# Rank rows of a conditioned projection made by 30 small products, with the transfer in four pieces and GpSimd's splits moved

**Trace summary.** The page is one execution under the profiler, slowest core; times in us unless marked ns, Lnnn a source line. Parts: engine busy times, 40 slices in busy tenths (PEclk is TensorE's granted clock), DMA queues, the critical chain, the costliest instruction groups (busy, mean ns, idle before and its releaser), DMA issues.

```text
span 282.9 us, 4415 instructions
## 1 busy us (share of the span) xinstructions
PE 244.7 (86%) x1546; PEld 181.5 (64%) x1546; DVE 205.9 (73%) x364; ACT 174.9 (62%) x348; POOL 107.1 (38%) x79
## 2 busy tenths in 40 slices
PE   7684989899986989999960876899899999999993
PEld 2372544455563758888640876787588888888882
DVE  5099897787866788766798999959756665566564
ACT  1034646556556758999716435667577888778881
POOL 5088000000000048584469787400284484473110
PEclk9756899999999799999996678999999999999999
DMA  7823100000000039401004000000294211000001
GB/s 172 282 76 111 41 0 2 3 0 2 2 2 0 0 78 386 138 16 58 0 12 140 0 0 1 2 0 2 56 370 173 74 20 58 0 0 3 0 0 74
DMA packets 5059, 16.67 MB, mean 59 GB/s; under 512 B 589, under 2 KB 589, under 8 KB 4973
## 3 DMA queue, kind: packets, MB, share of 16 engines
q1 hardware_dynamic: 5038, 16.40, 18.2%
HBM read 15.81 MB, written 0.59 MB: 58 GB/s over the span
## 4 chain that ended last, share of the span: by engine, by line
PE 68%; DVE 17%; ACT 7%; issue 4%; DMA 3%; DVEq 0%
PE bank L307 67%; DMA early<-in_cond_pack 3%; ACT probs L664 3%; DVE early L1156 2%; DVE g_lo L1116 1%; ACT g_hi L664 1%; DVE val L1165 1%; DVE negm L969 1%; DVE total L1186 1%; ACT bank L664 1%; DVE bank L1171 1%; DVE cbs L1125 1%; ACT early L664 1%; ACT val L664 1%; DVE urep L960 1%
## 5 line engine op out<-in xcount | busy, mean ns | idle before, releaser
L1116 DVE TENSOR_TENSOR g_lo<-bank,g_hi 128x512 fp32r<-128x512 f32 x96 | 66.1, 690 | 40.1 <-ACT bank L664 38.4
L1269 POOL TENSOR_TENSOR x<-x,weighted 128x512 f32<-128x512 f32 x26 | 33.6, 1291 | 65.3 <-DVE weighted L1103 33.8
L664 ACT ACTIVATE g_hi<-bank 128x512 fp32r<-128x512 f32 x64 | 38.3, 598 | 18.8 <-PE bank L307 18.7
L307 PE MATMUL bank<-g_hi,w_hi 128*128 128x512 f32 x96 | 38.6, 402 | 3.7 <-DVE g_lo L1116 3.0
L307 PE MATMUL bank<-mo_hi,w_hi 128*128 128x512 f32 x96 | 38.6, 402 | 0.4 <-DVE mo_lo L944 0.4
L664 ACT ACTIVATE bank<-bank 128x512 f32<-128x512 f32 x64 | 38.0, 594 | 0.0
L307 PE MATMUL bank<-g_hi,w_lo 128*128 128x512 f32 x96 | 37.9, 395 | 0.0
L307 PE MATMUL bank<-g_lo,w_hi 128*128 128x512 f32 x96 | 37.9, 395 | 0.0
L307 PE MATMUL bank<-mo_hi,w_lo 128*128 128x512 f32 x96 | 37.7, 392 | 0.0
L307 PE MATMUL bank<-mo_lo,w_hi 128*128 128x512 f32 x96 | 37.7, 392 | 0.0
L1269 POOL TENSOR_TENSOR x<-xhs,weighted 128x512 f32<-128x512 f32 x2 | 2.6, 1291 | 74.9 <-DVE weighted L1100 74.9
(11 more groups left out here) (161 smaller groups left out, 416.8 us busy)
## 6 DMA issues: line engine op xcount, KB each, us to landing
raw<-in_w_layer SPq DMA_DIRECT2D x8, 512.0 KB, 3.6
probs<-comb_rows SPq DMA_DIRECT2D x7, 512.0 KB, 5.2
val<-comb_rows SPq DMA_DIRECT2D x6, 512.0 KB, 8.0
raw<-in_w_layer SPq DMA_DIRECT2D x8, 256.0 KB, 2.7
early<-in_cond_pack SPq DMA_DIRECT2D x1, 1145.6 KB
xT<-in_x_t SPq DMA_DIRECT2D x1, 512.0 KB, 10.3
out_t<-x SPq DMA_DIRECT2D x2, 256.0 KB, 2.0
const<-in_const_pack SPq DMA_DIRECT2D x1, 469.0 KB, 11.0
```

The costliest lines, as they stand in the source:

```text
L307: return nc.tensor.matmul(dst, lhs, rhs, start=start, stop=stop, **kw)
L664: return nc.scalar.activation(dst, src, func, **kw)
L1116: v.tensor_tensor(g_lo[:, c % 3, :], bank[1 + c % 3][:], g_hi[:, c % 3, :].bitcast(F32), ALU.subtract).then_inc(lo_done, 1)
L1269: p.tensor_tensor(x1[:, tokens], before[:, tokens], weighted[:, j % 2, :], ALU.add).then_inc(acc_done, 1)
```

**Timings so far.**

| what | value |
|---|---|
| median of three runs | 287.89 us |
| profiled execution, its own time | 284.71 us |
| its span | 282.9 us |
| TensorE matmul busy (PE) | 244.7 us, 86% |
| VectorE busy (DVE) | 205.9 us, 73% |
| ScalarE busy (ACT) | 174.9 us, 62% |
| GpSimd busy (POOL) | 107.1 us, 38% |
| granted TensorE clock, mean | 0.934 |

**Task.**

```python
def _L0_cond_ref(x, mu, W_dec, b_dec, V):          # mu: 8 x 64, K = 30 ranks
    U = (mu @ W_dec + b_dec).reshape(B, IN_DIM + 1, K)
    param = jnp.einsum('bik,kj->bij', U, V)
    return jnp.einsum('bsd,bde->bse', x, param[:, :-1, :]) + param[:, -1, :][:, None, :]
...
x = x + _L0_ffn_ref(_L0_cond_ref(x, cond_512, ...), ...)     # attention and 8 experts
x = x + _L1_ffn_ref(_L1_cond_ref(x, cond_512, ...), ...)     # the same kind of block again
```

**Patch.** The decoder weights lie by rank (30 x 128 columns instead of 32 x 128), and come in four transfers, each with a semaphore of its own. Each rank is one product with 128 columns of weights and 8 of conditions, which gives U of that rank with the dimension on the partitions. One copy per engine (16 ranks by VectorE, 14 by ScalarE) spreads it into `urep`. x is loaded ahead of the projection pack, and the projection's own product stands behind the first half of the products with x. On VectorE, `vst`'s subtractions and `ident16` stand behind `wst`, and GpSimd's weight splits wait for them.

```diff
-COND_AT, COND_W = columns(("cond", ROWS), ("ubias", 128), ("kaff", D), ("oaff", D), ("wdec", ROWS * D))
+COND_AT, COND_W = columns(("cond", ROWS), ("ubias", 128), ("kaff", D), ("oaff", D), ("wdec", RANK * D))
+U_PIECES = (0, 8, 16, 23, RANK)
+U_SPLIT = 16
...
-        def u_copy(blk, n):
-
-            return (urep[:, :, blk, :].rearrange("p b (c k) -> p b c k", c=4)[:, :, :, 4 * n:4 * n + 4],
-                    view(bank[4 + n], 0, [[1, BATCH], [32, 4], [128, 4]]))
...
+        def u_copy(n):
+
+            a, b = ((0, U_SPLIT), (U_SPLIT, RANK))[n]
+            return (urep[:, :, :, a:b], view(bank[4 + n], 0, [[1, BATCH], [0, 4], [BATCH, b - a]]))
...
-            sp.dma_start(condp, cond_pack[:]).then_inc(ld_cond, 16)
+            for n in range(len(U_PIECES) - 1):
+                at = COND_AT["wdec"][0]
+                cols = slice(at + D * U_PIECES[n] if n else 0, at + D * U_PIECES[n + 1])
+                sp.dma_start(condp[:, cols], cond_pack[:, cols]).then_inc(ld_cond[n], 16)
+            sp.dma_start(xT[:], x_t[:]).then_inc(ld_x, 16)
             sp.dma_start(projp[:], proj_pack[:]).then_inc(ld_proj, 16)
-            sp.dma_start(xT[:], x_t[:]).then_inc(ld_x, 16)
...
-            pe.wait_ge(ld_cond, 16)
+            cond = CP("cond")[:, 0:BATCH]
             a = COND_AT["wdec"][0]
-            for n in range(2):
-                for c in range(4):
-                    m = mm(bank[1 + n][32 * c:32 * c + 32, :], CP("cond"),
-                           condp[:, a + D * (8 * c + 4 * n):a + D * (8 * c + 4 * n + 4)], tile_position=(0, 32 * c))
+            for n in range(len(U_PIECES) - 1):
+                pe.wait_ge(ld_cond[n], 16)
+                for r in range(U_PIECES[n], U_PIECES[n + 1]):
+                    m = mm(bank[4 + r // U_SPLIT][:, BATCH * (r % U_SPLIT):BATCH * (r % U_SPLIT + 1)],
+                           condp[:, a + D * r:a + D * (r + 1)], cond)
                 m.then_inc(u_mm, 1)
-
-            cond = CP("cond")[:, 0:BATCH]
-            mm(bank[0][:, 0:8], CP("ubias"), cond)
-            mm(bank[0][:, 8:16], CP("kaff"), cond)
-            mm(bank[0][:, 16:24], CP("oaff"), cond).then_inc(style_mm, 1)
-
-            pe.wait_ge(ld_proj, 16)
-            mm(bank[3][:, 0:QKV], PP("vt"), PP("w")).then_inc(wstack_mm, 1)
-
-            pe.wait_ge(u_rows, 2)
-            for k in range(8):
-                nc.tensor.transpose(bank[4 + k // 4][:, 128 * (k % 4):128 * (k % 4 + 1)],
-                                    urows[:, 128 * k:128 * (k + 1)], PP("ident")).then_inc(u_tr, 1)
+                if n == 0:
+                    mm(bank[0][:, 0:8], CP("ubias"), cond)
+                    mm(bank[0][:, 8:16], CP("kaff"), cond)
+                    mm(bank[0][:, 16:24], CP("oaff"), cond).then_inc(style_mm, 1)
...
-            for b in range(BATCH):
-                m = mm(bank[1 + b // PER_HALF][:, SEQ * (b % PER_HALF):SEQ * (b % PER_HALF + 1)],
-                       urep[:, b, :, :].rearrange("p a b -> p (a b)"), xT[:, SEQ * b:SEQ * (b + 1)])
-                if b % PER_HALF == PER_HALF - 1:
-                    m.then_inc(t_mm, 1)
+            for half in range(HALVES):
+                for b in range(half * PER_HALF, (half + 1) * PER_HALF):
+                    m = mm(bank[1 + half][:, SEQ * (b % PER_HALF):SEQ * (b % PER_HALF + 1)],
+                           urep[:, b, :, :].rearrange("p a b -> p (a b)"), xT[:, SEQ * b:SEQ * (b + 1)])
+                m.then_inc(t_mm, 1)
+                if half == 0:
+                    pe.wait_ge(ld_proj, 16)
+                    mm(bank[3][:, 0:QKV], PP("vt"), PP("w")).then_inc(wstack_mm, 1)
...
-            act.wait_ge(u_mm, 2)
-            activate(urows[:, 512:1024], bank[2][:], ACT.Copy).then_inc(u_rows, 1)
-            act.wait_ge(u_tr, 8)
-            for blk in range(4):
-                ins = activate(*u_copy(blk, 1), ACT.Copy)
-            ins.then_inc(u_copied, 1)
+            act.wait_ge(u_mm, len(U_PIECES) - 1)
+            act.wait_ge(urep_clear, 1)
+            activate(*u_copy(1), ACT.Copy).then_inc(u_copied, 1)
...
+            v.memset(urep[:, :, :, RANK:ROWS], 0.0).then_inc(urep_clear, 1)
...
-            dve.wait_ge(u_mm, 1)
-            v.tensor_copy(urows[:, 0:512], bank[1][:]).then_inc(u_rows, 1)
-
-            dve.wait_ge(ld_proj, 16)
-            dve.wait_ge(wstack_mm, 1)
-            link(v.tensor_tensor(wfull[:], bank[3][:, 0:QKV], PP("bias"), ALU.add))
-            v.tensor_copy(ident16[:], PP("ident"))
-            dve.wait_ge(u_tr, 8)
-            for blk in range(4):
-                ins = v.tensor_copy(*u_copy(blk, 0))
-            ins.then_inc(u_done, 1)
             dve.wait_ge(style_mm, 1)
...
-            v.tensor_copy(wc[:], wfull[:])
+            dve.wait_ge(u_mm, 1 + U_PIECES[1:].index(U_SPLIT))
+            v.tensor_copy(*u_copy(0)).then_inc(u_done, 1)
+
+            dve.wait_ge(ld_proj, 16)
             link(v.tensor_copy(vst[:], PP("vrep")))
+            dve.wait_ge(wstack_mm, 1)
+            link(v.tensor_tensor(wfull[:], bank[3][:, 0:QKV], PP("bias"), ALU.add))
+            link(v.tensor_copy(wc[:], wfull[:]))
             for rows in (slice(32, 64), slice(96, 128)):
-                v.tensor_tensor(vst[rows, :], PP("vrep")[rows, :], vst[rows, :].bitcast(F32), ALU.subtract)
                 ins = v.tensor_tensor(wc[rows, :], wfull[rows, :], wc[rows, :].bitcast(F32), ALU.subtract)
             link(ins)
...
             v.tensor_copy(view(wst[:, 1, :], 16, [[32, HEADS]]), PP("one").to_broadcast([128, HEADS])).then_inc(wstack_done, 1)
+            for rows in (slice(32, 64), slice(96, 128)):
+                ins = v.tensor_tensor(vst[rows, :], PP("vrep")[rows, :], vst[rows, :].bitcast(F32), ALU.subtract)
+            v.tensor_copy(ident16[:], PP("ident")).then_inc(vst_done, 1)
...
+            pool.wait_ge(vst_done, 1)
             for k in range(6):
                 split_weights(k)
```

More of the change, by code:

```diff
@@ L108, in program @@
         probs = sb("probs", [128, 2, 4, 512])
-        urows = probs[:, 0, 0:2, :].rearrange("p a b -> p (a b)")
         urep = sb("urep", [128, BATCH, 4, ROWS])
@@ L173, in near_soft @@
             return tiles if t is None else tiles[:, t, :, :]
-        def u_copy(blk, n):
-            return (urep[:, :, blk, :].rearrange("p b (c k) -> p b c k", c=4)[:, :, :, 4 * n:4 * n + 4],
-                    view(bank[4 + n], 0, [[1, BATCH], [32, 4], [128, 4]]))
-        ld_proj, ld_cond, ld_x, ld_const = sem("ld_proj"), sem("ld_cond"), sem("ld_x"), sem("ld_const")
+        def u_copy(n):
+            a, b = ((0, U_SPLIT), (U_SPLIT, RANK))[n]
+            return (urep[:, :, :, a:b], view(bank[4 + n], 0, [[1, BATCH], [0, 4], [BATCH, b - a]]))
+        ld_proj, ld_x, ld_const = sem("ld_proj"), sem("ld_x"), sem("ld_const")
+        ld_cond = [sem(f"ld_cond{n}") for n in range(len(U_PIECES) - 1)]
         ld_w = [sem("ld_w_even"), sem("ld_w_odd")]
@@ L185, in program @@
         wstack_mm, wstack_done = sem("wstack_mm"), sem("wstack_done")
-        u_mm, u_rows, u_tr, u_done, u_copied = sem("u_mm"), sem("u_rows"), sem("u_tr"), sem("u_done"), sem("u_copied")
+        u_mm, u_done, u_copied, vst_done = sem("u_mm"), sem("u_done"), sem("u_copied"), sem("vst_done")
         style_mm, ubias_done, style_done = sem("style_mm"), sem("ubias_done"), sem("style_done")
@@ L213, in program @@
             sem("soft_all"), sem("inv_made"), sem("inv_spread"), sem("inv_tr"), sem("inv_read"))
+        urep_clear = sem("urep_clear")
         dve_chain, pool_chain = sem("dve_chain"), sem("pool_chain")
@@ L1335 @@
     oaff = np.concatenate([t["L1_cond_o_aff_w"].T, t["L1_cond_o_aff_b"][None]], 0)
-    by_rank = np.zeros((COND + 1, ROWS, D), f32)
-    by_rank[:, :RANK] = wdec[:, :D].transpose(0, 2, 1)
-    cond_pack = np.concatenate([cond, ubias.reshape(COND + 1, 128), kaff, oaff, by_rank.reshape(COND + 1, ROWS * D)], 1)
+    by_rank = wdec[:, :D].transpose(0, 2, 1)
+    cond_pack = np.concatenate([cond, ubias.reshape(COND + 1, 128), kaff, oaff, by_rank.reshape(COND + 1, RANK * D)], 1)
     V = t["L0_cond_V"]
```

**Outcome.** The edit cost 0.75% of the run time.

The changed kernel takes 288.79 us (median of 20 runs, 285.14 to 294.41) against 286.09 us (20 runs) before: ratio 1.0075, 95% interval 1.0045 to 1.0104. The ratio compares the fast runs alone, those within 1.5% of the fastest of their kernel; by the medians of all runs it is 1.0094. A second set of runs (6 of the changed kernel, 11 of the kernel before) gave 1.0131 (1.005 to 1.0212). The changed kernel is a little slower, by less than 2%. Its profiled execution has a span of 289.8 us at a mean granted clock of 0.894, against 0.934 in the trace of before, so the spans are not set beside each other; the openings are.

The account below looks back on a forecast made before the run. The opening was taken to decide, through the rank products' price: 12.9 us from 6.5, then copy, products with x and VectorE's tail, starting the parts near 27.1 us, 2.2 later; 1.2 written after slack. Predicted 289.0 us, range 284.8 to 292.4.

Parts of the forecast that it names:

- about 1.2 us: Whole kernel: net loss written into the forecast, after some of the opening's 2.2 us delay goes back into slack.
- The 0.30: Rank rows on TensorE: us per 65x8 product, from a like pair at 33 us that took 0.61 us.
- The clock falls in the rank rows: Rank rows on TensorE: some 13 of 33 products at 0.30 us and 20 at 0.45, 12.9 us from 6.5.
- VectorE's tail (2.3, 0.8 and 1.2): Opening, behind the projection product: 2.3 us without interference, 0.8 for the moved operations, 1.2 for four low halves.
- the tail without interference: VectorE's tail in the opening, with no slow casts beside GpSimd's delayed splits: 2.3 us.
- The part products start 2.2 us later: End of the opening: the 128x512 part products start near 27.1 us, against 24.92 us before.
- the way to a gain: Opening: at full clock 33 products at 0.30 end at 16.4 us, parts start near 23; about 286 us in all.
- the way to slower: All 33 at 0.50 us; splits behind 28 us hold VectorE in first attention block: about 294 us; over 2% slower 0.11.

**Why the prediction was nearly right in the time and wrong in the place.**

The prediction was no change over 2%, a small loss likelier, 289.0 us; measured were 288.79 us and a ratio of 1.0075. That the two times agree to 0.2 us is luck: the forecast added about 1.2 us to the 287.89 us of three runs, while over 20 runs the kernel before took 286.09 us, and the medians moved by 2.7 us.

**The main cause of the small movement is that two parts of the change cancel ahead of the part products** (the 128x512 products that start the attention). These started at 24.95 us after the change, and before it at 24.92 us (24.11 to 25.19 over four traces).

- One part costs 4 us. With the new rank rows and the new place of the projection product, but GpSimd's splits of the expert weights left where they were, the part products start at 28.92 us instead of 24.92. VectorE's work on the projection weights cannot begin before 20.7 us (before the change it began at 14.6 to 15.7), because the projection product stands behind the rank products (which end at 17.25 us) and behind half of the products with x. Its place alone is worth 2.38 us: put ahead of the products with x, the part products start at 22.57 us. The new rank rows as such delay nothing as a rule: the products with x started at 17.94 us, and before at 17.19 in the trace that the forecast read, but at 18.00 to 18.27 in three others.
- The other part gives 4 us back. Holding GpSimd's splits behind VectorE's tail (its last casts and subtractions on the projection weights) moves the part products from 28.92 to 24.95 us; on the old rank rows it moves them to 22.89 us, 2 us ahead of before. A cast from SBUF that took 1.26 us beside a split took 0.23 us without one. The low halves of `ts`, which read PSUM as well, took 2.25 us for eight with splits beside them in both kernels, and 2.25 us with the splits moved far behind. The Trainium skill says in the table of GPSIMD Engine Reference, § 1. Specifications, that GpSimd's SBUF interfaces are shared with VectorE and contended by instructions in a 2-port mode or with two SBUF inputs. The trace agrees for the demodulation's square, which reads SBUF twice (1.03 against 0.17 us), and that the casts are held (1.26 against 0.23 us); no row shows in which mode the casts run.

That the two parts come out equal is a coincidence of sizes; nothing in the change makes them so.

Point by point:

1. A rank product costs 0.30 us at the full clock and 0.45 to 0.50 us at half: about right at half clock, too high at the full one. It is 0.23 us at a granted clock of 1.00 (33 records in 3.79 us) and 0.44 us at 0.50 (33 records in 7.19 us). The 0.30 was taken from one pair of products that was busy for 0.61 us; that counts the last record, 0.26 us long, in full, while in a gapless stream the next starts 0.115 us after it. So in the time that the forecast gave to the full clock (3.9 us; measured 3.8) not 13 of the 33 products passed but 16 to 17. The rank rows end at 17.25 us, not 19.4, and the products with x start at 17.94 us, not 20.
2. The clock falls in the rank rows: right, at 10 us. With 14 wide fillers among them it fell at 12 us, and pairs of products with one filler then took 1.09 instead of 0.58 us. The Trainium skill says of the clock (TensorE: Matmul & The Clock Gate, § What's actually happening) that it follows how busy TensorE has been recently, and names two states, 1.2 and 2.4 GHz. The rows agree on the two levels (1.00 and 0.50); but it fell here although rank records had filled TensorE since 6.28 us.
3. Behind the start of the products with x come half of them (1.8 us), the projection product (1.0) and VectorE's tail (2.3, 0.8 and 1.2): 7.1 us forecast, 7.0 us measured (17.94 to 24.95). This step was right, as was the tail without interference.
4. The part products start 2.2 us later: wrong, they start at the same time. The error is that of the first point (1.9 us) and rank work that began at 6.28 instead of 6.5 us.
5. If the clock stays full, the part products start near 23 us (the way to a gain): its own terms (rank rows to 16.4 us, 0.6 for the copy, 7.1 behind) make 24.1. The clock did not stay full.
6. Splits moved beside the attention hold VectorE's small operations (the way to slower): it happens, but small. One demodulation step took 0.92 or 1.03 us instead of 0.17. In one trace this stayed off the chain, in the other it cost 0.3 us.

So the forecast time was met for a reason that the prediction did not give: the loss of about 0.75% does not arise in the opening. Behind the attention, the stretch from the first routing to the end is the same (194 to 196 us in every trace of both kernels). The attention took 62.5 to 71.9 us in four traces of the kernel before and 69.0 and 65.6 us in two of the changed one, and it goes with its granted clock: 62.5 us at 0.95 and 71.9 at 0.79 before, 65.6 at 0.90 and 69.0 at 0.81 after, where the line through the first two has 65.4 and 70.7.

The timed runs point the same way. Of the runs that the two ratios use, 15 of the changed kernel had a mean granted clock of 0.922; 17 runs of the kernel before, chosen alike, had 0.931; they belong to the second set and to the experiments, since no clock is on record for those of the first set. Their mean times are 287.4 and 285.1 us, 2.2 us apart; the changed kernel's own runs go from 285.2 us at 0.934 to 289.3 us at 0.909, 1.6 us per 0.01. The lower clock thus goes with 0.009 x 160 = 1.4 us of these 2.2 us. Where both ran at 0.934 they took 285.1 and 285.2 us after, 284.5 to 285.2 before; at 0.928, 285.8 and 286.4 after, 285.0 to 285.8 before: some 0.4 us more at the same clock, about what the demodulation costs. This is a correlation, and an inexact one, since half-clock time in the opening lowers the mean without moving the part products. Whether the change itself makes the attention lose the clock more often, or these executions did by chance, stays open.

**What to carry to other kernels.**

Take the price of many small products from the distance of their starts in a long gapless stretch, at the granted clock that they will run at, and not from the busy time of a few of them. When one consumer needs two chains, look at which of them is moved behind the other: here a 0.85 us product placed behind a longer chain took back 2.4 of the 4 us that the quicker tail gave. Moving GpSimd's SBUF work away from VectorE's casts from SBUF was worth 2 us with the old rank rows and 4 us with the new ones, and what it then runs beside has to be looked at too.

**What the runs showed that was not expected.**

- A cast of 128x16 took 1.24 us beside a split and 0.17 us without, and one of 128x128 took 1.26 and 0.23 us: both ended together with GpSimd's subtraction (1.39 and 1.26 us), so its length set the cost and not the size of the cast.
- Fourteen 128x512 fillers among 33 rank products bought 2 us of full clock and cost as much: the products with x started at 18.27 instead of 17.94 us.
- Traces of one and the same kernel differ by 9 us in the attention (62.5 to 71.9 us), at a granted clock of 0.95 and 0.79 there, far more than the change moved.
